# A three-layer model with experts: smaller loads first in the first phase, and the start of the last phase moved into the experts phase

## The edit

In the first phase the four small loads that the first products need are issued ahead of the rows of sequence 1. The other five small loads have a semaphore of their own (`splat_in`), which TensorE and VectorE await behind the loop over the sequences. In the fourth phase VectorE does eight steps of the fraction for every tile. GpSimd stores the result at tile NS - 3 and loads it back at tile NS - 2, TensorE turns it behind tiles NS - 4 and NS - 3, and VectorE makes the columns of Green's function and adds them to sequence 0 behind the product of tile NS - 2. Behind that of tile NS - 1 it normalises sequence 0. The fifth phase starts with the turned products at once. The loads of `w_ff1` and `w_ff2` move to the start of the fourth phase, into parts of `x_all`, and VectorE waits for its two subtractions from them before it writes the values.

```diff
                 load(0)
-                load(1)
                 sp.dma_start(splat[:, :], T["splat"]).then_inc(w_in, 16)
                 sp.dma_start(srow[:, 0, :], row_of(T["sscale"], P)).then_inc(w_in, 16)
                 sp.dma_start(srow[:, 1, :], row_of(T["simp"], P)).then_inc(w_in, 16)
                 sp.dma_start(RW[:, :, S:SE], T["Wr"].rearrange("(c p) e -> p c e", p=P)).then_inc(w_in, 16)
-                for b in range(2, B):
+                for b in range(1, B):
                     load(b)
-                sp.dma_start(We[:, :, :], T["We"].rearrange("(c p) e -> p c e", p=P)).then_inc(w_in, 16)
-                sp.dma_start(Wd[:, :], T["Wd"]).then_inc(w_in, 16)
-                sp.dma_start(be[:, :], column(T["be"])).then_inc(w_in, 16)
-                sp.dma_start(btT[:, :], T["btT"]).then_inc(w_in, 16)
-                sp.dma_start(bdb[:, :], row_of(T["bd"], S)).then_inc(w_in, 16)
+                sp.dma_start(We[:, :, :], T["We"].rearrange("(c p) e -> p c e", p=P)).then_inc(splat_in, 16)
+                sp.dma_start(Wd[:, :], T["Wd"]).then_inc(splat_in, 16)
+                sp.dma_start(be[:, :], column(T["be"])).then_inc(splat_in, 16)
+                sp.dma_start(btT[:, :], T["btT"]).then_inc(splat_in, 16)
+                sp.dma_start(bdb[:, :], row_of(T["bd"], S)).then_inc(splat_in, 16)
...
                 mm.then_inc(g_turned, 1)
                 pe.wait_ge(gT_ready, 1)
                 pe.wait_ge(cb_taken, B)
+                pe.wait_ge(splat_in, 16 * NWS)
                 for c in range(C):
                     last = M(cb[:, 0, 0:B * S], We[:, c, :], gT[:, c, :, :].rearrange("p b s -> p (b s)"), start=(c == 0), stop=(c == C - 1))
...
                 ve.wait_ge(enc_done, 1)
+                ve.wait_ge(splat_in, 16 * NWS)
                 V.tensor_scalar(encT[:, :, :].rearrange("p s b -> p b s"), cb[:, 0, 0:B * S].rearrange("p (b s) -> p b s", s=S),
                                 be[:, 0:1], 0.0, ALU.add, ALU.max).then_inc(enc_ready, 1)
...
-        dz = sb("dz", [2 * B, 2, N])
+        room = sb("room", [P, 2, N])
+        dz = room[0:2 * B, :, :]
...
+        fr = room[0:2 * NT, 0, 0:2 * P].rearrange("p (k n) -> p k n", n=P)
+        gf = room[:, 1, 0:6 * NT].rearrange("p (k t) -> p k t", t=NT)
+        fb = room[:, 1, 6 * NT:8 * NT]
+        stats0, mv0, rv0 = sb("stats0", [P, J, 6]), sb("mv0", [P, J, 2]), sb("rv0", [P, 2, J])
+        area = G["x_all"][:, :, :].rearrange("p t d -> p (t d)")
+        Wf1 = area[:, 3 * HW // P * N:4 * HW // P * N].rearrange("p (c n) -> p c n", n=F)
+        Wf2 = area[:, 2 * HW // P * N:3 * HW // P * N].rearrange("p (f n) -> p f n", n=D)
+        xh0 = area[:, 0:J * D].rearrange("p (j d) -> p j d", d=D)
+        gcol, anti, dcol, wbk = G["gcol"], G["anti"], G["dcol"], G["wbk"]
+        TURN_F, FB, ADD_F = NS - 4, NS - 2, NS - 2
...
                 sp.dma_start(G["Wqkv"][:, :, :], T["w_qkv"].rearrange("(c p) n -> p c n", p=P)).then_inc(next_in, 16)
+                sp.dma_start(Wf1, T["w_ff1"].rearrange("(c p) n -> p c n", p=P)).then_inc(next_in, 16)
+                sp.dma_start(Wf2, T["w_ff2"].rearrange("(c p) n -> p c n", p=P)).then_inc(next_in, 16)
                 for m in range(2 * HW // P):
...
                 with sp.Fori(0, NS) as k:
                     store(k)
-                sp.wait_ge(z_ready, 1)
-                for way in range(2):
-                    for c in range(2):
-                        sp.dma_start(T["cf"][way, c], z[way * B:(way + 1) * B, c, :]).then_inc(z_out, 16)
                 G["signals"].clear_old(sp)
                 sp.wait_ge(z_out, 64)
-                sp.wait_ge(next_in, 16 * (2 + 4 * C + 1 + 2 * HW // P + F // P + 3))
+                sp.wait_ge(next_in, 16 * (2 + 4 * C + 3 + 2 * HW // P + F // P + 3))
...
                         pool.wait_ge(b_in, 16)
+                    if i == NS - 3:
+                        pool.wait_ge(z_ready, 1)
+                        for way in range(2):
+                            for c in range(2):
+                                nc.gpsimd.dma_start(T["cf"][way, c], z[way * B:(way + 1) * B, c, :]).then_inc(z_out, 16)
+                    if i == NS - 2:
+                        pool.wait_ge(z_out, 64)
+                        for k in range(2):
+                            nc.gpsimd.dma_start(fr[:, k, :], T["cf"][k].rearrange("c b (j n) -> (c b j) n", n=P)).then_inc(f_in, 16)
                     if 4 <= i < 4 + NT:
                         nc.gpsimd.tensor_tensor(y_all[:, i - 4, :], y_all[:, i - 4, :], bbk[:, :], ALU.add).then_inc(b_added, 1)
+                pool.wait_ge(var0_ready, 1)
+                nc.gpsimd.tensor_tensor(rv0[:, 1, :], rv0[:, 0, :], G["mhalf"][:, 0:J], ALU.pow).then_inc(rs0_ready, 1)
                 pool.wait_ge(b_added, NT)
...
-                with act.Fori(0, NS - 2) as k:
+                with act.Fori(0, FB - 1) as k:
                     body(k + 1)
+                act.wait_ge(f_turned, 1)
+                A(fb, FP[:, 1, 0:2 * NT], ACT.Copy).then_inc(fb_ready, 1)
+                for i in range(FB, NS - 1):
+                    body(i)
                 body(NS - 1, last=True)
...
                     outputs(k, e)
+                    if k == TURN_F:
+                        pe.wait_ge(f_in, 32)
+                        nc.tensor.transpose(FP[:, 0, 0:2 * NT], fr[:, 0, :], ident[0:2 * NT, 0:2 * NT])
+                        nc.tensor.transpose(FP[:, 1, 0:2 * NT], fr[:, 1, :], ident[0:2 * NT, 0:2 * NT]).then_inc(f_turned, 1)
+                    if k == TURN_F + 1:
+                        pe.wait_ge(fb_ready, 1)
+                        M(FP[:, 2, 0:2 * NT], anti[:, :], fb, start=True, stop=True).then_inc(fb_turned, 1)
                 turn_hidden(NS - 2)
                 gates(NS - 1, expert(NS - 1))
...
+                def tile(t):
+                    return y_all[:, t, :]
+
+                def green_columns():
+                    ve.wait_ge(fb_turned, 1)
+                    bwd = FP[:, 2, 0:2 * NT].rearrange("p (c b j) -> p c b j", c=2, j=J)
+                    link(V.tensor_tensor(gf[:, 0:2, :], FP[:, 0, 0:2 * NT].rearrange("p (c t) -> p c t", c=2), dcol[:, :, :], ALU.subtract))
+                    for c in range(2):
+                        half = gf[:, c, :].rearrange("p (b j) -> p b j", j=J)
+                        for j in range(J):
+                            la = V.tensor_tensor(half[:, :, j], bwd[:, c, :, J - 1 - j], half[:, :, j], ALU.add)
+                    link(la)
+                    link(V.tensor_tensor(gf[:, 2:4, :], gf[:, 0:2, :], gf[:, 0:2, :], ALU.mult))
+                    link(V.tensor_tensor(gf[:, 4, :], gf[:, 2, :], gf[:, 3, :], ALU.add))
+                    link(V.reciprocal(gf[:, 5, :], gf[:, 4, :]))
+                    V.tensor_tensor(gcol[:, 0, :], gf[:, 0, :], gf[:, 5, :], ALU.mult)
+                    link(V.scalar_tensor_tensor(out=gcol[:, 1, :], in0=gf[:, 1, :], scalar=-1.0, in1=gf[:, 5, :], op0=ALU.mult, op1=ALU.mult))
+
+                def first_green():
+                    ve.wait_ge(next_in, 16 * (2 + 4 * C + 3 + 2 * HW // P + F // P + 3))
+                    ve.wait_ge(b_added, J)
+                    for k in range(2):
+                        for j in range(J):
+                            la = V.scalar_tensor_tensor(out=tile(j), in0=wbk[:, k, :], scalar=gcol[:, k, j:j + 1], in1=tile(j),
+                                                        op0=ALU.mult, op1=ALU.add)
+                        link(la)
+
+                def first_norm():
+                    for j in range(J):
+                        la = V.bn_stats(stats0[:, j, :], tile(j))
+                    link(la)
+                    for j in range(J):
+                        la = V.bn_aggr(mv0[:, j, :], stats0[:, j, :])
+                    link(la)
+                    V.tensor_scalar(rv0[:, 0, :], mv0[:, :, 1], 1e-5, None, ALU.add).then_inc(var0_ready, 1)
+                    ve.wait_ge(rs0_ready, 1)
+                    for j in range(J):
+                        la = V.tensor_scalar(xh0[:, j, :], tile(j), mv0[:, j, 0:1], rv0[:, 1, j:j + 1], ALU.subtract, ALU.mult)
+                    la.then_inc(xh0_ready, 1)
+                    ve.wait_ge(xh0_ready, 1)
+
                 t = 1
                 for i in range(NS):
                     product(i)
-                    last = min(N, t + (8 if i < 40 else 7))
+                    if i == NS - 2:
+                        green_columns()
+                        first_green()
+                    if i == NS - 1:
+                        first_norm()
+                    last = min(N, t + 8)
                     for k in range(t, last):
                         scan(k)
...
-        Wf2 = v_odd[:, :, :].rearrange("p j n -> p (j n)").rearrange("p (f n) -> p f n", n=D)
+        Wf2 = area[:, 2 * HP * N:3 * HP * N].rearrange("p (f n) -> p f n", n=D)
+        xh0 = area[:, 0:J * D].rearrange("p (j d) -> p j d", d=D)
...
-                for k in range(2):
```

(50 more changed lines are left out.)

## What the kernel has to compute

```python
# layer 0: attention through S = 64 "splats"
d2 = maximum(x2 + s2 - 2 * einsum('bnd,sd->bns', x, splat_positions), 0)
infl = exp(-0.5 * d2 / scales**2) * abs(splat_importance)
gathered = einsum('bns,bnd->bsd', infl, x) / total
enc = relu(gathered @ We + be)
trans = einsum('bsd,sde->bse', enc, Wt) + bt
dec = trans @ Wd + bd
...
# layer 1, attention branch
d = complex(V + 2, -gamma)                # (8, 512)
a = cf_scan(d)                            # a_i = d_i - 1 / a_(i-1), 511 steps
b = cf_scan(d[:, ::-1])[:, ::-1]          # the same from the other end
G = 1 / (a + b - d)                       # Green's function
x = x + stack([G.real, G.imag]) @ w_bk + b_bk
xn2 = layernorm(x, ln2_g, ln2_b)
qkv = xn2 @ w_qkv + b_qkv
heb = hebbian_scan(q, k, v, gamma)        # attention with decay, computed in blocks
x = x + heb @ w_out + b_out
x = x + gelu(layernorm(x) @ w_ff1 + b_ff1) @ w_ff2 + b_ff2
# layer 1, experts branch: 2 of 8 experts for each row
out = einsum(gelu(x @ gate0_e) * (x @ gate1_e), linear_e, combine)
```

## Baseline

| | before |
|---|---|
| median of 3 runs | 2196.06 us |
| lowest and highest run | 2192.38 and 2201.72 us |
| profiled execution: its own time | 2191.35 us |
| profiled execution: span of the trace | 2189.6 us |
| busy: TensorE (PE), VectorE (DVE), ScalarE (ACT), GpSimd (POOL) | 91%, 59%, 35%, 19% of the span |
| granted TensorE clock over the span | 0.941 |
| phase 1, start of the first product | 18.42 us |
| fourth phase, first product to last | about 1072 to 1497 us |
| fifth phase, first product for the queries and keys | 1519.87 us |

### Its profile

One profiled execution on the slowest core, in us unless ns is written; L12 is line 12 of the kernel. 1 busy time (PEld: TensorE's weight loads), 2 busy tenths in 40 slices (PEclk: granted clock), 3 DMA queues, 4 the chain that ended last, 5 costly groups with the idle time before them and its releaser, 6 DMA issues. The chain is left out here.

```text
span 2189.6 us, 27852 instructions
## 1 busy us (share of the span) xinstructions
PE 1985.2 (91%) x8864; PEld 1110.2 (51%) x8864; DVE 1300.2 (59%) x3992; ACT 775.5 (35%) x1403; POOL 408.0 (19%) x381
## 2 busy tenths in 40 slices
PE   5978999999999999875599999996899999999997
PEld 5734344444444444345355566663346556555556
DVE  5544655656465655663788887772455655555453
ACT  4112544445444444521233333332122332332322
POOL 2120000000001000621422221111222312321321
PEclk9788999999999999955699999997999999999998
DMA  8362332323334231337211111112001001011010
GB/s 256 105 190 74 99 107 63 110 82 98 91 93 127 74 97 30 100 111 276 68 44 44 44 44 49 44 45 93 15 6 44 20 25 44 20 32 32 20 39 29
DMA packets 108525, 163.40 MB, mean 75 GB/s; under 512 B 21240, under 2 KB 69464, under 8 KB 108264
## 3 DMA queue, kind: packets, MB, share of 16 engines
q1 hardware_dynamic: 90264, 114.63, 16.6%
q0 software_dynamic: 13904, 42.87, 6.5%
q10 hardware_dynamic: 4224, 4.19, 0.7%
HBM read 108.14 MB, written 52.97 MB: 74 GB/s over the span
## 5 line engine op out<-in xcount | busy, mean ns | idle before, releaser
L1025 DVE TENSOR_REDUCE nm<-MX 128x2 f32<-128x1024 f32 x256 | 312.8, 1222 | 278.0 <-PE MX L909 277.0
L825 ACT ACTIVATE PT<-EX 128x512 f32<-128x512 f32 x512 | 277.6, 596 | 101.1 <-PE EX L897 98.7
L1641 PE MATMUL gp<-gate,xT 128*128 x568 | 258.1, 597 | 0.6 <-ACT xT L1591 0.6
L2121 DVE TENSOR_TENSOR pm<-S,wd 128x512 f32<-128x512 f32 (+3 forms) x256 | 113.7, 486 | 156.5 <-PE S L1988 156.2
L1641 PEld LDWEIGHTS gp<-gate,xT 128*128 128x128 f32 x568 | 103.3, 192 | 104.4 <-issue 104.4
L922 PE MATMUL AV<-PT,V 128*32 128x512 f32 x1024 | 143.1, 633 | 0.3 <-ACT OT L860 0.3
L897 PEld LDWEIGHTS EX<-Qs,Ks 50*128 50x128 f32 x512 | 49.2, 189 | 185.2 <-issue 89.6
L897 PE MATMUL EX<-Qs,Ks 50*128 50x512 f32 x512 | 132.2, 513 | 10.0 <-DMA Qs<-nmp 5.4
L1649 PE MATMUL yp<-lin,hidT 128*128 x568 | 134.4, 380 | 0.8 <-ACT hidT L1608 0.8
L909 PE MATMUL MX<-Ks,Qs 48*128 48x512 f32 x512 | 117.2, 452 | 18.0 <-DVE nm L1025 17.6
L1577 POOL DMA_INDIRECT xt<-scratch_xs,token_of x71 | 71.2, 1003 | 315.8 <-PE txp L1626 312.2
(11 more groups left out here) (376 smaller groups left out, 3330.3 us busy)
## 6 DMA issues: line engine op xcount, KB each, us to landing
W<-in_W POOLq DMA_DIRECT2D x16, 1024.0 KB, 6.6
scratch_parts<-parts SPq DMA_DIRECT2D x32, 512.0 KB, 3.7
Qs<-scratch_parts SPq DMA_DIRECT2D x192, 64.0 KB, 2.2
Ks<-scratch_parts SPq DMA_DIRECT2D x192, 64.0 KB, 2.2
scratch_ys<-ysb SPq DMA_DIRECT2D x71, 128.0 KB, 1.7
gate<-in_gate SPq DMA_DIRECT2D x16, 512.0 KB, 11.7
x_all<-in_x SPq DMA_DIRECT2D x8, 512.0 KB, 6.4
Wt<-in_Wt SPq DMA_DIRECT2D x8, 512.0 KB, 5.8
```

The source lines that it names most:

```text
L825: A(PT[:, t % 2, 2 * p + e, :], EX[:, (4 * t + 2 * p + e) % 3, :], ACT.Exp).then_inc(e_done, 1)
L1025: v.tensor_reduce(nm[:, g % 2, :, s], MX[:, :, :], AX.X, ALU.max, negate=True).then_inc(max_taken, 1)
L1641: mm = M(gp[:, g, :], xT[:, c, :], gate[:, c, ds(e, 1), g * HID:(g + 1) * HID].squeeze(1), start=(c == 0), stop=(c == C - 1))
L2121: V.tensor_tensor(pm[:, t % 2, e, 0:n], S[:, (2 * t + e) % 3, 0:n], weights(b, c), ALU.mult).then_inc(p_ready, 1)
```

## Forecast, written ahead of the run

It took two stretches with TensorE idle, phase 1's start and the boundary before the fifth phase, as what matters: 2196 - 8 (phase 1) - 13.5 (boundary) + 1.5 (2 MB) - 2 (clock) = 2174 us, range 2165 to 2184.

## On the chip

The edit saved 0.77% of the run time.

| | before | after |
|---|---|---|
| median | 2195.24 us (8 runs) | 2177.2 us (8 runs) |
| lowest and highest run | 2187.76 and 2201.72 us | 2169.83 and 2183.92 us |
| profiled execution: its own time, its span | 2191.35, 2189.6 us | 2180.22, 2178.5 us |
| granted TensorE clock over the span | 0.941 | 0.941 |
| second phase starts | 116.27 us | 109.67 us |

The ratio is 0.9923, with a 95% interval of 0.99 to 0.9947: 16.9 us less by the ratio (2195.24 x 0.0077), 18.0 by the medians.

A forecast was written before the change was run, and what follows sets the result against it.

The forecast's parts named there:

- Phase 1: Start of phase 1: splat products done while ScalarE normalises, so the loop over the sequences starts about 8 us earlier.
- The fear that a DMA share of 95%: Phase 1: DMA, 95% busy from 42 to 60 us, may give part of the 8 us back; part of the 2200 us case.
- The end of the fourth phase: Between fourth and fifth phase: only last store and phase's end remain; products start near 1500.5 instead of 1516.94, 16.4 us earlier.
- The price of the crowded last tiles: Last tiles of the experts phase: 1.4 us for TensorE's turning, 1.4 us for VectorE's delay of the last hidden product.
- The 2 MB at the start of the fourth phase: Start of the experts phase: 2 MB more may hold up the first gathers and stores, 1.5 us lost.
- The eighth step of the fraction: VectorE in the experts' tiles: eight steps fit, as seven leave 0.90 us idle and a step takes 0.62.
- The clock: TensorE clock, at 0.50 from 1505 to 1525 us: a shorter idle time may keep it up, 2 us won.
- the boundary: From the experts' last product to the fifth phase's first large work: 16.4 us won, 13.5 left after the last tiles' costs.

## Looking back

### Why the prediction was right

The prediction gave 2174 us in a range of 2165 to 2184, faster by over 0.5% with a chance of 0.90. The measured median is 2177.2 us, 18.0 below the kernel before (16.9 by the ratio of 0.9923). The main cause is that two idle stretches of TensorE were cut that nothing else covered. At the start of phase 1 it was some 7 us. Between the last product of the experts and the first of the last phase it was 13.2 us (19.5 became 6.3), of which 3.4 were paid for by a longer experts phase. Put into the kernel before alone, the new order of loads in phase 1 brought a ratio of 0.9964 (7.9 us), the new boundary alone 0.9954 (10.1 us). The mechanism was right; several of its terms missed in size.

- Phase 1, predicted 8 us, measured 6.6 to 7.2. The start of the second phase moved from 116.27 to 109.67 us, and by 7.2 us between the two kernels made of one part each. The prediction let the loop start where ScalarE ends its first normalisation, with the rows of the later sequences landed. Those of sequence 1 had not landed: VectorE waited 1.90 us for them, the splats' tables stood behind, and the loop started 6.8 us earlier (13.97 instead of 20.77 us). That this wait made the difference is read from the rows; no run tried it. The fear that a DMA share of 95% would take the gain back did not come true: from the fourth sequence on the loop kept its 5.09 us for each.
- The end of the fourth phase, mis-sized. The prediction let the fifth phase's products start 3.1 us behind the last product of the experts (1500.5 against 1497.41 us); it was 6.3 us (1504.28 against 1497.97). It counted the last store and SyncE, and not GpSimd, to which the change gives the power for the norm of sequence 0. GpSimd's drain, the instruction with which it ends the phase, takes 7.30 us, began at 1496.6 us, and held all engines for 2.6 us. With GpSimd's power left out the phase ended 2.64 us sooner, and the idle stretch was 3.6 us. The Trainium skill (VectorE: DVE Perf Modes, The DRAIN you can't avoid) puts the drains of the preamble and postamble at about 12 ns, constant, on all five engines. Those at the end of this phase took 7 ns on SyncE, 10 on VectorE, 414 on ScalarE, 1487 on TensorE and 7300 on GpSimd, and for the end of a phase the measurement decides.
- The price of the crowded last tiles, predicted 2.8 us, measured 1.6. The prediction counted 1.4 us for TensorE's turning of the fraction's result, which delayed the tiles by 0.4, and 1.4 us for VectorE, from some 9 us of work behind the last tile but one. That work was 5.6 us behind a wait of 1.4 for TensorE, and it made the next hidden product come 7.64 us behind the one before it instead of 5.82. In all VectorE brought the last hidden product 2.2 us later than before; TensorE filled part of that time with the outputs of the tile before, and its last product ended 1.6 us later.
- The 2 MB at the start of the fourth phase, predicted 1.5 us, measured 1.8 to 2.1 (1.2 in the execution with the new boundary alone). The prediction named the first gathers and stores, and it was the stores: the eight small loads behind the two large ones took 9.11 us to issue instead of 4.14, the first store stood behind them, and ScalarE waited 6.44 us for it, while TensorE waited for no gather in those tiles. With the two loads moved behind the 40th store the phase was 2.05 us shorter.
- The eighth step of the fraction costs nothing, as predicted: VectorE's idle time before a tile's product fell from 0.90 to 0.27 us, and tiles 40 to 60 take 5.82 us in both.
- The clock, predicted 2 us won, showed no gain clear of the scatter. The prediction took the shorter idle time for short enough. TensorE's last product ended at 1497.97 us and the next work began 6.3 us later at a granted clock of 0.50 (1.2 GHz), as in the kernel before after a longer rest. The Trainium skill (TensorE: Matmul & The Clock Gate, What's actually happening) says that the throttled state is the default and activity releases it, and the trace agrees. Two windows of the changed kernel at the start of the fifth phase, with the busy time of PE, PEld, DVE, ACT and POOL and then the granted clock, DMA share and GB/s:

```profile
1504.28:1509.28 5.00, 4.04 (x11) 2.63 (x12) 0.84 (x3) 1.56 (x2) 3.41 (x4) 0.50 0.63 200
1509.28:1514.28 5.00, 5.00 (x9) 2.07 (x9) 1.19 (x3) 3.06 (x3) 3.83 (x4) 0.72 0.55 166
```

The clock stands at half speed for 5 us and rises within the next 5. The 28 products of the queries and keys, in the kernel before and in the changed one, took 15.02 and 14.69 us:

```profile
1519.87 15.02 PE L2031 MATMUL WB<-xT,Wqkv 128*128 128x512 f32 x28 [0.96 <-ACT xT L1921]
```

```profile
1507.21 14.69 PE L2104 MATMUL WB<-xT,Wqkv 128*128 128x512 f32 x28 [0.96 <-ACT xT L1996]
```

That 0.3 us is less than this stretch differs between executions. From the phase's first product to the last of the 28 it took 18.0 and 16.7 us behind rests of 19.5 and 19.3 us (the kernel before, and with the new loads of phase 1 alone). Behind rests of 6.3 us it took 17.6, 18.0 and 17.3 us (the changed kernel, with the new boundary alone, and with the two large loads moved behind the 40th store). With GpSimd's power left out the rest was 3.64 us, near the 3.1 of the prediction, and the stretch took 17.2 us. The first eight products then ran at the full clock, 1.16 us instead of 1.97, but it stood at 0.50 right behind them:

```profile
1505.52 1.16 PE L2097 MATMUL WB<-ident,x_all 128*128 128x128 f32 x8 [3.64 <-DVEq L2257]
```

Together the boundary won 9.8 us by the trace (the first product of the fifth phase comes 439.06 us after the start of the fourth instead of 448.88) where 12.0 were predicted without the clock. So both gains came out somewhat smaller than predicted and that of the clock did not show; the predicted 22 us are 18 in the medians. The misses partly cancel, and that is luck: the end of the phase, the clock, phase 1 and the 2 MB were taken some 6 us too well in all, the last tiles 1.2 us too dear. The two profiled executions alone would have told of 11: in the second phase, which the change does not touch, the granted clock fell twice after and never before, 3.8 us, and it fell once more in the fifth phase. That the single falls of the clock are chance is inferred from the six executions profiled: the second phase had two in each of the four with the new order of the loads, and none and four in the two with the old order. What sets them off was not tried.

### What to carry to other kernels

An idle stretch of the busiest engine between two phases is worth its length, less what the end of a phase must cost. That end is set by the last of all engines, drains included, so work moved into the tail should not go to an engine that had already ended early, least of all one with a drain of 7 us. Large loads for later stand best behind the first stores, where they cannot hold up the small loads that those stores wait for. Where the executions differ by 2 us for each short fall of the clock, compare phases counted from their own start, not whole spans of single profiles.

### What the runs showed of the hardware

- The drain of GpSimd at the end of a phase took 6.9 to 7.7 us in the phases in which GpSimd issues DMAs (7.74, 7.30 and 7.68 us in the second, fourth and fifth phase of the changed kernel) and 1.6 to 2.2 us in the two others. It took as long 20 us after the last of those DMAs (7.30 us) as right behind it (6.89 us, the kernel before). What sets its length was not tried.
- SyncE needed 9.11 us instead of 4.14 to issue eight loads of 128 numbers each when 2 MB had been issued just before them.
- In dense work the granted clock fell for short times, seen as 0.97 or 0.98 in a window of 100 us, at changing places in the same instructions, and cost about 2 us each time.
